# Attention of a four-layer kernel: the transposes of the probabilities issued ahead of the next unit's scores, and their copies ahead of its mask and maximum

### What does this kernel compute?

```python
# B, S, D = 2, 1024, 256; H, KVH, DH = 16, 4, 128; WIN = 128
q = (x @ Wq.T).reshape(b, s, H, DH)
k = (x @ Wk.T).reshape(b, s, KVH, DH)
v = (x @ Wv.T).reshape(b, s, KVH, DH)
q = q * cos + _rotate_half(q) * sin
k = k * cos + _rotate_half(k) * sin
...
scores = jnp.einsum('bhqd,bhkd->bhqk', q, k) * scale
mask = iq >= ik - WIN
scores = jnp.where(mask[None, None, :, :], scores, -inf)
attn = jax.nn.softmax(scores, axis=-1)
out = jnp.einsum('bhqk,bhkd->bhqd', attn, v)
out = out.transpose(0, 2, 1, 3).reshape(b, s, H * DH)
return out @ Wo.T
```

### What does the change do?

Two pairs of calls change places. In each turn TensorE transposes the probabilities of u-2 first and then computes the scores of u+1. VectorE, after the inverse of u, copies the transposed bank of u-2 first and then does mask and maximum of u+1. No instruction is added or taken away; ScalarE and GpSimd keep their order.

```diff
@@ -516,10 +516,10 @@
                 def one_round(it, b):
                     for u in range(NU):
                         after, before = unit_after(it, b, u), unit_before(it, b, u)
+                        if before:
+                            transposes(*before)
                         if after:
                             scores(*after)
-                        if before:
-                            transposes(*before)
                         for x in projected(u) + multiplied(u):
                             item(it, b, x)
 
@@ -622,10 +622,10 @@
                     for u in range(NU):
                         after, before = unit_after(it, b, u), unit_before(it, b, u)
                         invert(it, u)
+                        if before:
+                            copy_halves(dve, before[0], before[2], 0)
                         if after:
                             row_max(*after)
-                        if before:
-                            copy_halves(dve, before[0], before[2], 0)
                         for x in ropes(it, u - 2):
                             rest_turned(it, b, x)
                         for x in ropes(it, u - 1):
```

### What did one profiled run look like?

How to read it: one execution, slowest core, us unless ns; L and a number is a source line. 1 busy time by engine, 2 the same in 40 slices (tenths; PEclk the granted TensorE clock), 3 DMA queues, 4 the chain that set the end, 5 groups by cost and what they waited for, 6 DMA issues and landing times. The chain is left out here.

```text
span 3296.5 us, 50055 instructions
## 1 busy us (share of the span) xinstructions
PE 2782.7 (84%) x16112; PEld 2206.1 (67%) x16112; DVE 2200.8 (67%) x3777; ACT 1649.5 (50%) x3284; POOL 1356.7 (41%) x1263
## 2 busy tenths in 40 slices
PE   6988998999889719991479999999999972888898
PEld 5666766666667519991358888888888851555598
DVE  5666556566665327664579999999999968333354
ACT  4434444344343204440357877777777741334443
POOL 3545556556464230003126666666666642000100
PEclk9999999999999859995689999999999985999899
DMA  4000000000000132322322333333333221222222
GB/s 145 1 7 6 17 8 1 22 7 1 13 1 1 50 127 97 113 69 62 98 72 98 122 113 107 117 116 104 120 110 110 94 87 38 64 65 71 82 102 90
DMA packets 168553, 224.63 MB, mean 68 GB/s; under 512 B 12384, under 2 KB 137312, under 8 KB 163424
## 3 DMA queue, kind: packets, MB, share of 16 engines
q1 hardware_dynamic: 165216, 213.02, 19.5%
q0 software_dynamic: 3072, 8.39, 0.8%
HBM read 178.38 MB, written 42.99 MB: 67 GB/s over the span
## 5 line engine op out<-in xcount | busy, mean ns | idle before, releaser
L759 POOL TENSOR_TENSOR attn_probs<-attn_probs,attn_rinv 128x1024 f32<-128x1024 f32 (+6 forms) x256 | 355.7, 1396 | 312.7 <-DVE attn_rinv L609 303.5
L687 ACT ACTIVATE attn_probs<-attn_score,attn_nmax 128x1024 f32<-128x1024 f32 (+6 forms) x256 | 213.7, 835 | 242.0 <-DVE attn_nmax L604 235.6
L502 PE MATMUL attn_score<-attn_kT,attn_qT 128*128 128x512 f32 (+3 forms) x1248 | 309.7, 377 | 15.8 <-ACT attn_probs L687 15.4
L483 PE MATMUL attn_bank<-attn_pT,attn_V 128*128 128x512 f32 (+3 forms) x832 | 318.2, 534 | 0.9 <-ACT attn_pT L564 0.9
L751 POOL TENSOR_TENSOR attn_rs<-attn_raw,attn_in_rope 64x512 f32<-64x512 f32 x160 | 238.9, 1493 | 191.2 <-ACT attn_raw L664 184.9
L1826 ACT ACTIVATE ssm_decay<-ssm_decay,ssm_tab 128x128 f32<-128x128 f32 x1024 | 312.2, 392 | 0.0
L512 PE MATMUL attn_tbank<-main_ident,attn_probs 128*128 128x128 f32 x1376 | 206.5, 284 | 85.1 <-DVE attn_pT L562 67.7
L483 PEld LDWEIGHTS attn_bank<-attn_pT,attn_V 128*128 128x128 f32 x832 | 159.8, 196 | 151.8 <-issue 131.2
L502 PEld LDWEIGHTS attn_score<-attn_kT,attn_qT 128*128 128x128 f32 x1248 | 217.9, 191 | 54.2 <-issue 10.5
L1743 PE MATMUL ssm_ybank<-ssm_wout,ssm_yg 128*128 128x256 f32 x1024 | 245.5, 383 | 2.5 <-issue 2.5
L512 PEld LDWEIGHTS attn_tbank<-main_ident,attn_probs 128*128 128x128 f32 x1376 | 161.5, 145 | 124.0 <-issue 52.7
(11 more groups left out here) (283 smaller groups left out, 6214.1 us busy)
## 6 DMA issues: line engine op xcount, KB each, us to landing
ssm_decay<-sums_rows SPq DMA_DIRECT2D x128, 512.0 KB, 3.7
ssm_eacb<-decay_rows SPq DMA_DIRECT2D x224, 128.0 KB, 3.1
ffn_w_in<-moe_w_dram SPq DMA_DIRECT2D x16, 1024.0 KB, 6.1
logit_rows<-soft_logits SPq DMA_DIRECT2D x32, 512.0 KB, 3.2
comb_logits<-logit_rows SPq DMA_DIRECT2D x16, 1024.0 KB, 4.8
moe_in<-disp_zeros SPq DMA_DIRECT2D x4, 1280.0 KB, 8.5
ffn_rows<-moe_in SPq DMA_DIRECT2D x8, 640.0 KB, 7.1
moe_out<-ffn_result SPq DMA_DIRECT2D x8, 640.0 KB, 6.4
```

Of the source, the lines that this page charges most:

```text
L483: last = nc.tensor.matmul(out[:, q0:], V[b][:, j, :], pT[c][:, j, q0:], start=(j == 0), stop=(j == nb - 1))
L502: last = nc.tensor.matmul(score[u % 2][:, c0:c1], qp[:, i * P:(i + 1) * P], kp[:, c0:c1], start=(n == 0), stop=(n == 2))
L687: nc.scalar.activation(probs[u % NP][:, 0:keys_of(i)], score[u % 2][:, 0:keys_of(i)], ACT.Exp, bias=nmax[:, u % NP:u % NP + 1], scale=1.0, ...
L759: nc.gpsimd.tensor_tensor(row, row, rinv[:, u % NP:u % NP + 1].broadcast_to([P, keys_of(i)]), ALU.mult)\
```

### How fast was the old version?

| what | value |
|---|---|
| time, median of 3 runs | 3294.28 us (3290.23 to 3297.55) |
| profiled execution: time, span | 3298.29 us, 3296.5 us |
| busy over the span: TensorE, VectorE, ScalarE, GpSimd | 84%, 67%, 50%, 41% |
| 700 to 800 us, inside the attention: TensorE, VectorE, ScalarE, GpSimd | 92.95, 59.47, 42.01, 53.55 us |
| granted TensorE clock in that stretch | 0.97 |

### What was expected?

The prediction took TensorE, 93% busy in mid-stage, to set the attention (about 1040 of 3294 us). An idle of 0.68 us in 48 turns gave 33 us more, so 3327 us, range 3284 to 3372.

### What happened to the run time?

Slower: a run takes 1.6% more time than it did.

The kernel takes 3347.61 us (median of 4 runs, 3341.9 to 3356.49) against 3294.16 us before: 53.5 us more, ratio 1.0159, interval 1.0143 to 1.0175. It lies in the attention. Its scores ran from 56.2 to 1092.7 us before; they now run from 55.9 to 1145.5 us, 53.1 us longer. (The two profiled executions themselves are 43.6 us apart, as the rest of the kernel took some 9 us less in the one of after.) The work is the same: 16112 matmuls on TensorE, 2784.0 us busy where it was 2782.7.

What follows compares the result with a forecast made beforehand.

Steps and rivals of the forecast that it cites:

- Slower, by about 33 us: Whole kernel: 3327 us, range 3284 to 3372; chance of slower by over 0.2% was 68%, within 0.2% 10%.
- the sum: Attention turns without items in two turns ahead: 3.30 us chain, 2.62 us TensorE work, 0.68 us idle; 33 us total.
- The copy now lies inside VectorE's loop: On VectorE, the copy (0.68 us) lies between exponential and next maximum; before, it ran beside the exponential.
- TensorE asks for the copy earlier: At TensorE's transposes: copy needed 1.53 us earlier, no longer covered by scores; scores delivered up to 1.09 us later.
- The six turns of 32: Attention turns with no item in two turns ahead: TensorE idles 0.68 us in each of 48, 33 us.
- The other way out: Transposes' 57 waits for VectorE's copies shrink by 0.87 us each: kernel 3245 us; faster by over 0.2%: 22%.

### Why was the prediction right, and too small?

Main cause: VectorE's copy of the transposed bank went into the loop of maximum, exponential and inverse that releases the next scores. In the kernel after, the masks ahead of the maxima started 63.8 us in sum after both their scores and the inverse ahead of them had ended, and during 61.3 us of this VectorE was copying; before, it was 2.2 us. VectorE's new order alone, TensorE left as before, took 3332.94 us against 3297.39, 35.6 us more, where the whole change costs 53.5 us (3347.61 against 3294.16). With both new orders, but the copy moved out of this loop's way, ahead of the inverse, it took 3322.74 us, and 28.1 of the 53.5 us were gone.

In the following, a turn is what the engines issue for one unit (128 queries of one head), and an item is a projection or a product that TensorE does in some turns only.

- **Slower, by about 33 us, 3327 us in a range of 3284 to 3372.** The direction held, and the time of 3347.61 us lies in the range; the loss was 53.5 us, so the sum came to three fifths of it.
- **The copy now lies inside VectorE's loop.** Right, and the larger part. It was given as one of the costs, but the sum had its 0.68 us only in the wait of TensorE for the copy, and nothing for the maxima, exponentials and scores behind it. In one loop from inverse to inverse, the same unit in both kernels, the time grew from 1.97 to 2.63 us, and the copy in it takes 0.69 us. The Trainium skill has the general rule on the page "PSUM — Partial Sum Buffer", section "Engine vs sequencer instructions": the queues of VectorE, ScalarE and GpSimd are strictly first in, first out. The traces agree: with VectorE's order alone VectorE waited 82.0 us for transposes at its copy, and during 19.8 us of this the scores of the maximum behind it were already there. In the whole change the wait at the copy (58.9 us, 1.6 before) has no such part, as TensorE issues those scores behind the transposes; there it is the copying itself that holds the maximum.
- **TensorE asks for the copy earlier, since the scores no longer cover the wait.** Right, and harsh by itself: TensorE's new order alone took 3437.34 us, 140.0 us more, with 184.3 us of waits for VectorE's copies (66.7 before). VectorE's new order takes most of this back and leaves the 53.5 us. The two halves do not add up (140.0 + 35.6 against 53.5), so neither can be priced without the other; on top of VectorE's order, TensorE's adds the last 18 us. And in the whole change it is mostly other engines for which the transposes wait longer: 7.9 us more for VectorE's copies (66.7 to 74.6), but 33.9 us more for ScalarE's copies (12.3 to 46.2) and 12.0 us more for GpSimd's products (4.7 to 16.7). The sum had no term for these two. ScalarE's copy stands behind an exponential, whose wait for VectorE's maximum grew from 235.1 to 412.1 us; that this is what delays the copies fits the waits, but was not tested by itself.
- **The six turns of 32 with no item in the two turns ahead lose 0.68 us each, 48 in all, and in turns with items either order is covered.** This is the step that failed, in its size and in its count. In those six kinds of turn the idle time ahead of the transposes grew from 7.7 to 23.2 us, by 15.6 us and not by 33. Most of the rest stood in turns with one empty turn ahead, where it grew by 32.0 us: turn 6 of a head went from 53.2 to 71.2 us and turn 0 from 20.2 to 34.3 us. An item two turns back was not cover enough. So it is in part luck that 33 us came as near to the loss as they did: a term twice too large stood beside turns and waits put at nothing. The bound of the place is shown: with the old order put back only in the 15 turns of 32 that follow a turn without items, the kernel took 3305.57 us, and some four fifths of the loss were gone.
- **The other way out, the transposes' 57 waits for VectorE's copies each shorter by a maximum, 3245 us.** It did not come. The waits fell from 57 to 45, but their sum rose from 66.7 to 74.6 us. The Trainium skill, page "Perfetto Trace Analysis", section "Optimization Strategy", advises to find what a gap on the limiting engine waits for and to make that start sooner or end faster. With VectorE's order alone this wait did shrink, to 31.6 us, and the kernel was 35.6 us slower all the same: 54.5 us of waits for the exponential stood ahead of the scores instead, where 14.2 us had been.

A part of the loss that the prediction did not have is TensorE's clock. In the attention it was granted the lower of its two levels (1.2 GHz) in 12 stretches, 61.4 us in all, before, and in 19 stretches, 88.7 us, after; TensorE was busy for 51.1 and 77.2 us of these. Score matmuls of 512 columns followed one another every 427 ns in these stretches and every 234 ns outside (medians after), so an estimate of what the further 26.1 us of busy time cost is 26.1 x (1 - 234/427) = 12 us. The granted clock over the whole execution says the same for each of the runs: 0.920 to 0.924 after, 0.925 to 0.929 before. With VectorE's order alone it was 0.927 to 0.929, and the lower level lasted 61.4 us in the attention, as before, so its 35.6 us have no part of this; with the copy ahead of the inverse it lasted 64.9 us, so some of the 28.1 us that came back there is the clock's. The estimate of 12 us is most of the 18 us that TensorE's order adds on top of VectorE's, but why the clock fell more often was not tested.

What stays open: of the 25 us that remain with the copy ahead of the inverse, TensorE's order explains nothing. With the scores first it took 3321.42 us, 25.8 us above its kernel before, and with the transposes first 25.4 us. VectorE's wait for the transposes is there in both (117.9 and 82.1 us), and for 90.3 and 65.6 us of it the exponential of the inverse behind it had already ended; but it was not removed by itself, so that it carries these 25 us is argued and not shown.

### What carries over to other kernels?

In a chain that goes round several engines, look at what an engine does while it would wait anyhow: work put there cost nothing in the loop shown, and the same work put between the wait's end and the next link lengthened it by 0.66 us, nearly its whole 0.69. Work that waits for another engine did best here behind the instruction that feeds the loop, although its own consumer was the one that the profile showed waiting. And where two engines change order together, try each half alone: here one half cost 140.0 us, the other 35.6, and both 53.5.

### What did the hardware show that was not expected?

The 1248 score matmuls have 15.2 us more busy time after (324.9 for 309.7 us), with the same work. Their records at the upper clock level are as long as before: those of 512 columns, 768 in all, took 416 ns on average there (414 before). But 82 of the 768 ran at the lower level, at 638 ns, where 17 had before, at 654 ns. The mean granted clock of the attention's stretch, 0.96 after and 0.97 before, hardly shows this. So of the 53 us only 39.5 are idle time in the records ahead of scores and transposes (53.8 - 14.3), and a change that touched no matmul made some of them slower.
